# A third home for the convolution's rows, taps gathered on TensorE, scales turned earlier, two sums moved to VectorE and extra products in the lead

**Profiler page.** The page is one execution under the profiler, slowest core; times in us unless marked ns, Lnnn a source line. Parts: engine busy times, 40 slices in busy tenths (PEclk is TensorE's granted clock), DMA queues, the critical chain, the costliest instruction groups (busy, mean ns, idle before and its releaser), DMA issues. The chain is left out here.

```text
span 133.3 us, 2536 instructions
## 1 busy us (share of the span) xinstructions
PE 111.7 (84%) x850; PEld 86.5 (65%) x850; DVE 93.8 (70%) x251; ACT 63.4 (48%) x139; POOL 46.7 (35%) x56
## 2 busy tenths in 40 slices
PE   1759999999999999100599999999999999899970
PEld 1538599999898899000579886786868554554620
DVE  0086998979999970004996799897775687678762
ACT  4638799876758654000515754536464030503320
POOL 1117000056290768000366969876483000000000
PEclk9999999999999999955559999999999999999997
DMA  3899999600000010021029004969499699993223
GB/s 107 258 333 420 401 416 413 193 4 2 6 1 2 2 7 0 0 47 31 2 95 212 13 0 140 249 143 184 162 187 269 176 212 252 195 234 140 81 108 128
DMA packets 20623, 19.40 MB, mean 146 GB/s; under 512 B 3392, under 2 KB 16256, under 8 KB 20224
## 3 DMA queue, kind: packets, MB, share of 16 engines
q1 hardware_dynamic: 19456, 17.13, 48.4%
q10 hardware_dynamic: 1152, 2.10, 4.8%
HBM read 15.02 MB, written 4.20 MB: 144 GB/s over the span
## 5 line engine op out<-in xcount | busy, mean ns | idle before, releaser
L385 POOL TENSOR_TENSOR probs<-probs,row_inv 128x512 f32<-128x512 f32 x16 | 16.7, 1049 | 16.1 <-DVE row_inv L907 16.1
L1291 PE MATMUL bank<-keys_diag,queries 64*128 64x128 f32 x128 | 10.2, 303 | 11.2 <-DVE probs L897 11.2
L1265 PE MATMUL bank<-mixed_hi,qkv_sign 128*128 128x256 f32 x72 | 17.7, 288 | 0.0
L525 ACT ACTIVATE probs<-probs 128x512 f32<-128x512 f32 x16 | 10.0, 627 | 15.2 <-DVE probs L897 15.2
L1266 PE MATMUL bank<-mixed_lo,qkv_sign 128*128 128x256 f32 x72 | 16.9, 278 | 0.0
L1291 PEld LDWEIGHTS bank<-keys_diag,queries 64*128 64x128 f32 x128 | 8.6, 204 | 12.5 <-issue 12.4
L531 ACT ACTIVATE probsT<-bank 128x512 f32<-128x512 f32 x16 | 9.6, 598 | 11.6 <-PE bank L1303 11.5
L391 POOL TENSOR_TENSOR x_all<-x_all,o_out 128x512 f32<-128x512 f32 x7 | 8.9, 1273 | 15.8 <-DVE o_out L921 15.8
L1327 PE MATMUL bank<-wo_sign,attn_hi 128*128 128x512 f32 x32 | 14.2, 443 | 0.0
L1265 PEld LDWEIGHTS bank<-mixed_hi,qkv_sign 128*128 128x128 f32 x72 | 13.5, 188 | 0.5 <-ACT queries L515 0.2
L367 POOL TENSOR_TENSOR keys_diag<-kv,keymask 128x512 f32<-128x512 f32 x8 | 8.3, 1041 | 15.6 <-DVE calm L876 15.6
(11 more groups left out here) (132 smaller groups left out, 223.8 us busy)
## 6 DMA issues: line engine op xcount, KB each, us to landing
rows_sb<-x_turned SPq DMA_DIRECT2D x24, 256.0 KB, 4.6
x_all<-in_x_rows SPq DMA_DIRECT2D x4, 512.0 KB, 8.9
x_turned<-x_all ACTq DMA_DIRECT2D x8, 256.0 KB, 3.4
out_rows<-x_all SPq DMA_DIRECT2D x8, 256.0 KB, 2.1
qkvT_sb<-in_qkvT SPq DMA_DIRECT2D x4, 384.0 KB, 6.0
rows_sb<-in_qkv_rows SPq DMA_DIRECT2D x1, 1536.0 KB, 10.3
rows_sb<-in_wo_rows SPq DMA_DIRECT2D x1, 1024.0 KB, 13.2
woT_sb<-in_woT SPq DMA_DIRECT2D x1, 1024.0 KB, 15.2
```

The source lines that it names most:

```text
L385: pool.tensor_tensor(probs[:, t % 2, h, :, :], probs[:, t % 2, h, :, :], row_inv[:, t % 2, h, :].unsqueeze(2).to_broadcast([P, HALF, TOKENS]),
L525: nc.scalar.activation(probs[:, t % 2, h, :, :], probs[:, t % 2, h, :, :], ACT.Exp, scale=float(DIM) ** -0.5).then_inc(exp_ready, 1)
L1265: mm(dst, w, mixed_hi[:, ph, cols(i % 2, PAIR)], start=(ph == 0 and n % 2 == 0), stop=False)
L1291: last = mm(ps_scores[h][:, s * P:(s + 1) * P], queries[rows, PER_TILE * t + s, :, :], keys_diag[rows, t % 2, s, :, :].rearrange("p g k -> ...
```

**Timings so far.**

- median of three runs: 134.75 us (133.85 to 135.06)
- the profiled execution's own time: 135.08 us
- span of its instructions: 133.3 us
- what lies around the span: 1.78 us
- TensorE busy: 111.7 us (84%)
- VectorE busy: 93.8 us (70%)
- ScalarE busy: 63.4 us (48%)
- GpSimd busy: 46.7 us (35%)
- mean granted TensorE clock: 0.942

**Computes.**

```python
# x: (32 samples, 32 tokens, 512); cond: (32, 128)
att   = softmax(gelu(gelu(cond @ W0 + b0) @ W1 + b1) @ W2 + b2)        # 8 shares a sample
mixed = einsum('boi,bih->boh', einsum('bk,koi->boi', att, weight), x) + (att @ bias_k)[:, :, None]
q, k, v = (nan_to_num(mixed @ sign(W).T * mean_abs(W) * scale) for W in (Wq, Wk, Wv))  # 32 heads of 16, 8 k/v heads
y  = nan_to_num(attention(q, k, v) @ sign(Wo).T * mean_abs(Wo) * o_scale)
x1 = x + y
c  = grouped_conv1d(x1, conv_w, taps=9, groups=4) + (cond @ c_weight.T + bias)[:, :, None]
w  = top2_gates(softmax(c @ router_w.T + router_b))                     # 8 experts, rank 16
out = x1 + ((c @ A) * w) @ Bm * 8 / 16
```

**Patch.**

- `load_taps` with its 48 transfers is gone. One transfer loads the taps as they lie in DRAM into `conv_in` (it stands ahead of `woT` in SP's list). GpSimd makes a permutation matrix `conv_rows` (one copy), TensorE gathers the taps with it (`gather_conv`, 12 products of 32 by 32 outputs), and VectorE copies the result to `conv_w_sb` (`keep_conv_weights`).
- The scales' turn: with the 48 transfers gone, `store_o_scale` stands right behind the loads. `o_scales` moves two places up in VectorE's list, `bound_o` one row maximum up.
- The windows get a third home, in `qkv_sign`, which is free once the last q/k/v product is done. GpSimd clears its two edge columns (`clear_third`). `to_window(t)` now waits for `convolve(t - 3)`. In SP's list `store(1)` moves ahead of `to_window(7)`.
- The sum with x of tile 6 moves from GpSimd to VectorE, as tile 7's already was (`residual_late`).
- `keep_busy` issues products of `W0` with itself into an unused bank, two at each of four places of the lead.
- All five lists are put in another order in many places.

```diff
+        x1_win.append(qkv_sign[0:WINDOW, :, :].rearrange("p a n -> p (a n)")[:, 0:win_w].bitcast(F32)
+                      .rearrange("p (s g m) -> p s g m", s=PER_TILE, g=CONV_GROUPS))
...
+            sp.dma_start(conv_in[:, :, :], conv_w).then_inc(in_conv, 16)
             sp.dma_start(woT_sb[:, :, :], woT).then_inc(in_woT, 16)
...
-            def load_taps():
-                for shift in range(3):
-                    for ph in range(PHASES):
-                        for g in range(CONV_GROUPS):
-                            own = conv_w[ph * TOKENS + g * MEMBERS_IN:ph * TOKENS + (g + 1) * MEMBERS_IN, shift, :]
...
-                reached(sp, conv_done, t - 1)
+                if t == 2:
+                    sp.wait_ge(win_cleared, 6)
+                reached(sp, conv_done, t - 2)
...
-            load_taps()
+            store_o_scale()
             spread_o_scale()
...
+            to_window(6)
             store(0)
-            to_window(6)
+            store(1)
             to_window(7)
-            store(1)
...
-            residual(6)
...
+            def clear_third():
+                pool.wait_ge(qkv_done, 3 * (PAIRS - 1) + 3)
+                clear_window(2)
...
+            def keep_conv_weights():
+                dve.wait_ge(conv_w_done, 1)
+                v.tensor_copy(conv_w_sb[:, :, :].rearrange("p g o -> p (g o)"),
+                              ps_conv_w[0:WINDOW, 0:P]).then_inc(conv_w_ready, 1)
...
             scale_y(6, safe_o)
+            residual_late(6)
             attn_low(7)
...
+            def keep_busy(n):
+                for _ in range(n):
+                    mm(bank[7][:, 0:P], cond_sb[:, COND["W0"]], cond_sb[:, COND["W0"]], start=True, stop=True)
...
+            def gather_conv():
+                pe.wait_ge(in_conv, 16)
+                pe.wait_ge(conv_rows_ready, 1)
+                pe.wait_ge(mixed_full, 2 * PAIRS)
+                taps = conv_in[:, :, :].rearrange("p sh (q g o) -> p sh g q o", q=PHASES, g=CONV_GROUPS)
+                for shift in range(3):
+                    for g in range(CONV_GROUPS):
+                        last = mm(ps_conv_w[TOKENS * shift:TOKENS * (shift + 1), TOKENS * g:TOKENS * (g + 1)],
+                                  conv_rows[:, TOKENS * g:TOKENS * (g + 1)], taps[:, shift, g, :, :], start=True, stop=True)
+                last.then_inc(conv_w_done, 1)
```

More of the change, by code:

```diff
@@ L217, in build @@
         attn_done, attn_hi_ready, attn_lo_ready = sem("attn_done"), sem("attn_hi_ready"), sem("attn_lo_ready")
-        y_done, y_scaled, x1_ready, x1_last_ready = sem("y_done"), sem("y_scaled"), sem("x1_ready"), sem("x1_last_ready")
+        y_done, y_scaled, x1_ready, x1_late_ready = sem("y_done"), sem("y_scaled"), sem("x1_ready"), sem("x1_late_ready")
         x1_stored = [sem(f"x1_stored{t}") for t in range(TILES)]
-        windowed = [sem(f"windowed{n}") for n in range(2)]
+        windowed = [sem(f"windowed{n}") for n in range(3)]
         conv_done, conv_biased = sem("conv_done"), sem("conv_biased")
@@ L1028, in _ @@
             full_mixed(2, 1)
+            o_scales()
             turn_values(0)
             low_part(2, 0)
-            o_scales()
             row_tops(0, 0)
@@ L1046, in _ @@
             shift_rows(1, 1)
+            full_mixed(3, 1)
             low_part(3, 0)
-            full_mixed(3, 1)
             row_totals(1, 0)
             row_tops(2, 0)
+            row_inverses(1, 0)
+            shift_rows(2, 0)
+            attn_low(0)
+            row_tops(2, 1)
             row_totals(1, 1)
-            attn_low(0)
-            row_inverses(1, 0)
+            shift_rows(2, 1)
+            row_totals(2, 0)
             row_inverses(1, 1)
-            row_tops(2, 1)
-            shift_rows(2, 0)
-            shift_rows(2, 1)
+            turn_values(1)
+            row_inverses(2, 0)
             low_part(3, 1)
-            row_totals(2, 0)
-            guard_qkv(2, safe_qkv)
-            turn_values(1)
-            row_tops(3, 0)
-            row_inverses(2, 0)
-            row_tops(3, 1)
-            safe_o = bound_o()
-            shift_rows(3, 0)
+            row_totals(2, 1)
+            row_inverses(2, 1)
+            row_tops(3, 0)
+            safe_o = bound_o()
+            row_tops(3, 1)
+            shift_rows(3, 0)
+            guard_qkv(2, safe_qkv)
             shift_rows(3, 1)
@@ L1131, in _ @@
             gate_masks(1)
-            bias_conv(3)
             gate_weights(1)
             gate_apply(1)
+            bias_conv(3)
             scale_y(7, safe_o)
-            residual_last()
+            residual_late(7)
             finish(0)
@@ L1149, in _ @@
             finish(2)
+            bias_conv(6)
             gate_top(4)
@@ L1153, in _ @@
             gate_apply(4)
-            bias_conv(6)
             gate_top(5)
@@ L1164, in _ @@
             gate_weights(6)
+            finish(5)
             gate_apply(6)
-            finish(5)
             gate_top(7)
@@ L1429, in _ @@
             project_out(2)
+            attend(3)
             turn_probs(4, 0)
-            attend(3)
             score(6)
-            convolve(0)
             turn_probs(4, 1)
@@ L1437, in _ @@
             turn_probs(5, 0)
+            convolve(0)
             score(7)
@@ L1463, in _ @@
             ffn_up(2)
+            turn_conv(3)
+            ffn_down(1)
             convolve(4)
-            ffn_down(1)
             turn_gated(2)
@@ L1470, in _ @@
             turn_conv(4)
+            turn_conv(5)
             turn_gated(3)
-            turn_conv(5)
+            convolve(6)
             ffn_up(4)
+            ffn_down(3)
             ffn_up(5)
-            convolve(6)
-            ffn_down(3)
+            turn_conv(6)
             turn_gated(4)
             convolve(7)
-            turn_conv(6)
             ffn_down(4)
```

267 lines of the change are left out of this document (138 added, 129 removed).

**Estimate beforehand.** TensorE bounds the kernel, with one stall made by SP's queue. Span 133.3 - 11.0 - 2.3 (stall) + 1.6 (gathering) - 0.7 (lead) - 0.6 (end) = 120.3; median run 121.8 us, 8-in-10 range 119.2 to 125.0.

**After the run.** Run time went down by 7.4%.

The changed kernel takes 125.78 us (median of 4 runs, 124.24 to 127.2) where the kernel before takes 134.44 (133.85 to 135.06): a ratio of 0.926, with a 95% interval of 0.917 to 0.934. Run again on another chip it took 125.55 (6 runs), a ratio of 0.922 (0.915 to 0.928). Some executions of nearly every kernel here take 2 to 4 us more than the others (one took 6.5 more), and the ratio of 0.926 leaves those out. The profiled execution took 124.24, its span is 122.4, and both are to be laid beside the sum of the prediction: 120.3 for the span. So the forecast was right on the sign and on most of the size, inside its range for the profiled execution (the median of all four runs lies above that range), and 2.1 us too low on the span. (Of the sums with x, only tile 6's has moved to VectorE; tile 7's stood there in before.)

A forecast was written before the change was run, and what follows sets the result against it.

The forecast's parts named there:

- the stall: TensorE idle around 53 to 64 us, waiting for the scales: 11.0 of idle and 2.3 of slow clock go, 13.3 us.
- The lead: Work before the second pair's mixing, with extra products and mixing ahead of bias: 0.7 us gained, bounds 2.1 gained, 0.9 lost.
- extra products only delay: Rival in the lead: the products delay the shares, 0.9 us lost in place of 0.7 gained, 123.4 us; 13%.
- no longer stands behind GpSimd's bias: In the lead, the first mixing need not wait for GpSimd's bias and was let start at 10.2 us.
- The gathering: Twelve tap products in 24 passes on TensorE's path: 1.6 us added, with row-based estimates from 0.8 to 2.7.
- The end: Last windows and convolutions: third home lands window 7 sooner, 0.6 us gained, bounds 1.9 gained and 0.7 lost.
- The forecast's own range: Range 120.4 to 123.2 us around the forecast of 121.8, which was given 55%.
- the wider range of 119.2 to 125.0: Range in us for the measured time, meant to hold in 8 of 10 cases.
- new wait of VectorE: Rival in the reordered lists: VectorE falls behind by 3.3 us, giving 125.1 us; 7%.
- longer turn of the scales: Rival on SP's scales' store and load: twice 13.1 us gives 130.5 us (4%); at 36 us, 138 (3%).

The follow-up runs named there:

- the wide products: Changed kernel with one extra product of 480 columns at each of the four lead places instead of two of 128: median 128.23 us, ratio 0.946.
- the split kernel with three homes: Kernel before with scales' store and load between 24 and 24 tap transfers, plus third window home and changed order of windows and stores on SP: 123.04 to 126.02 us.
- the split kernel: Kernel before with only the scales' store and load moved between 24 and 24 of the 48 tap transfers: median 122.31 us, ratio 0.911.
- the kernel with old orders: Changed kernel without the eight extra products, with the lead's lists and tile 0's gate ordered as in the kernel before: median 125.77 us, ratio 0.932.

**Why the prediction was right or wrong.**

- **What bounds the kernel, and the stall: right.** SP's queue made it, and 13.3 us was near its price: the queue alone gave 13.2 and 12.4 of span in two profiles. The landing came at 44.9 (forecast 45.0), 6 us before it was wanted. What is left for the stall when the table's other terms are taken out is much the same: 11.01 + 1.93 (lead) + 0.68 (gathering) = 13.6 at the end of `project_out(1)`.
- **The lead: wrong, and this is the term that failed.** The sum had 0.7 gained, with bounds from 2.1 gained to 0.9 lost; it was 1.8 to 1.9 lost, outside the bounds, and twice alike (`score(0)` at 32.08 and 32.00, before 30.15). That is 2.6 us too little in a sum that was 2.1 too low. The rival "extra products only delay" had the mechanism, but with 13% and half the size. Three things were wrong in it. The products that do not fit were put at up to 1.1, and against a start that I let come sooner; measured is a direct delay of 1.2. The new order, with the mixing ahead of the bias, was counted as a gain ("no longer stands behind GpSimd's bias"); without the products its first row starts at 9.73, behind a wait of 1.36 for VectorE's mixing weights, where the bias could start at 9.2 to 9.5; that is 0.3 lost, and what else the order costs was not shown. And the dense part was never shortened: from its first row to the second pair it took 6.5 in after (10.99 to 17.51) as in before (9.25 to 15.76), 5.6 to 6.5 in the eight profiles without any extra product, 6.2 to 7.1 in the six with them. The Trainium skill, page "TensorE: Matmul & The Clock Gate", section "What's actually happening", says that activity lifts the slow rate; the wide products show TensorE with next to no hole from 2.7 us and long passes still at 16.2, so here the added activity brought no earlier change, and the measurement decides. The same section calls the change-over "run-variable"; the two executions at 17 and 19.7 us agree.
- **The gathering: the term was too high.** 0.68 in place of 1.6, below the row-based lower bound of 0.8. The nearest row, the score's narrow passes, was no good guide. The estimate from the page was 0.6 (same page, section "LDWEIGHTS (loading the stationary operand)": a weight load costs its columns); the measured 0.68 for 24 loads of 32 columns agrees with it, though that the loads set the time was not tried apart.
- **The middle: missed.** From the end of `project_out(1)` to that of `project_out(7)` before takes 36.17 and after 36.79. I had looked for waits of several us and not for the gate's new order, which is these 0.6.
- **The end: right in size, not in its reason.** 0.5 gained for 0.6 forecast. I gave the gain to the third home; with two homes the same order ends 1.9 later than before's, with three 0.5 sooner, and in the old order the home brought nothing that could be seen. Window 7 was forecast 1.9 sooner, and behind the end of `project_out(7)` it landed only 0.14 sooner (13.75 us against 13.89). It was issued 0.5 later (6.40 against 5.86), behind the store of tile 7's sum and `store(1)`, and its transfers took 4.6 to 6.3 where the prediction had 4.6. `conv(7)` starts at the landing in both kernels. So 0.14 of the 0.5 is the window's, and 0.3 is the order behind `conv(7)` (12.68 against 12.99), to which the prediction gave nothing.
- **A sum in the text.** The forecast's own range is called half of each bound. Half of 3.5 below and of 4.0 above would be 120.05 to 123.8, not 120.4 to 123.2. The profiled 124.24 lies outside both, and inside the wider range of 119.2 to 125.0.
- **The other rivals.** No new wait of VectorE (94.4 us of work, waits of 0.6 at most on TensorE behind the first load) and no longer turn of the scales (7.8 and 4.8 us, before 8.2 and 4.9).

The parts together: 120.3 + 2.6 (lead) - 0.3 (stall) - 0.9 (gathering) + 0.6 (middle) + 0.1 (end) = 122.4, as measured; the stall's term is what the others leave, so the sum closes by construction. That the profiled execution lies inside the forecast's range is in part luck: the lead's 2.6 was partly made up by the gathering's 0.9. The sum was made on one execution and has no term for differences such as those in the lead; why the changed kernel's median is 1.5 above its profiled execution was not shown.

**What to carry to other kernels.**

When one queue makes a stall, move the one transfer that is late before anything is rebuilt: here one moved call, and then a second, gave more than a change with a new gathering, a new home and five new lists. Filler work in a dependent chain must be priced by the hole of that chain into which it goes, and its benefit must be seen in the durations; look also at how far the first dense row moves in both orders. A further buffer lets transfers start sooner, and what that is worth depends on the order around it: 2.4 us in the new order, nothing that can be seen in the old one. Look at the weight loads too: a wait that hides behind the row before it, as at `conv(7)`, can still set the start of the last stretch.

**What the hardware showed beyond that.**

The granted clock reads 1.00 in the whole lead while passes of one shape take 0.24 and then 0.11 us, and the moment of the change lies at 15.9, 17 and 19.7 us in three executions of the same lead list. At the end of the profiled execution of the split kernel with three homes the granted clock fell to 0.50, the 1.2 GHz level, behind the 1.65 us in which TensorE waited for window 7 (stretches: us, PE busy, ..., PEclk, DMA share, GB/s):

```profile
107.00:109.00 2.00, 0.35 (x6) 0.12 (x8) 1.17 (x6) 0.46 (x2) 0.00 (x0) 1.00 0.99 234
109.00:111.00 2.00, 2.00 (x13) 0.84 (x11) 0.96 (x4) 0.42 (x1) 0.00 (x0) 0.85 0.30 114
111.00:112.00 1.00, 1.00 (x2) 0.30 (x1) 0.35 (x1) 0.17 (x1) 0.00 (x0) 0.50 0.00 0
```

There `ffn_down` and `ffn_up` took 1.68 and 1.79 us from start to start (110.37, 112.05, 113.84), in the split kernel 0.86 and 1.02: about 1.6 us lost on top of the wait. Behind a wait of 0.91 in the kernel with old orders it stayed at 1.00.
